# A late second gate vector, forward products of wmod, and Wout taken piece by piece

**Profile.** How to read it: one execution, slowest core, us unless ns; L and a number is a source line. 1 busy time by engine, 2 the same in 40 slices (tenths; PEclk the granted TensorE clock), 3 DMA queues, 4 the chain that set the end, 5 groups by cost and what they waited for, 6 DMA issues and landing times.

```text
span 1553.6 us, 23595 instructions; the slowest of 8 cores (1512.9 to 1553.6 us)
## 1 busy us (share of the span) xinstructions
PE 1267.8 (82%) x7555; PEld 617.3 (40%) x7555; DVE 665.5 (43%) x1724; ACT 434.6 (28%) x861; POOL 558.3 (36%) x614
## 2 busy tenths in 40 slices
PE   1327687989999999899893369999998999999995
PEld 0113343444444444444441134444444444454442
DVE  0103354666676666656656223323233333332331
ACT  1113244544455444554441001111111111111110
POOL 5000111221111222222123325665665666666651
PEclk9967898999999999999997679999999999999998
DMA  9998898998998988888779892289349528755522
GB/s 177 172 183 146 132 123 127 148 136 129 139 127 133 141 142 133 134 135 135 124 128 179 160 177 42 38 252 266 57 119 339 117 42 253 200 132 159 125 46 41
DMA packets 75606, 221.02 MB, mean 142 GB/s; under 512 B 41660, under 2 KB 42044, under 8 KB 64736
## 3 DMA queue, kind: packets, MB, share of 16 engines
q0 software_dynamic: 67712, 192.86, 70.1%
q1 hardware_dynamic: 7776, 26.65, 5.5%
HBM read 531.13 MB, written 88.67 MB: 399 GB/s over the span
## 4 chain that ended last, share of the span: by engine, by line
PE 51%; DMA 31%; issue 5%; DVE 5%; another core or an unknown queue 3%; POOL 3%; ACT 1%; DVEq 0%; POOLq 0%; ACTq 0%; SPq 0%
PE R L803 15%; DMA xres<-x 14%; PE R L572 10%; PE SB L829 8%; PE SA L829 8%; DMA y<-xres 6%; PE R L579 3%; DMA wqk<-w1b,widx 3%; DMA rg<-xrows,gidx 3%; PE T L547 2%; DMA wo<-wmod 2%; PE O L547 2%; DMA y<-yb,sidx 1%; POOL xres L390 1%
## 5 line engine op out<-in xcount | busy, mean ns | idle before, releaser
L993 ACT ACTIVATE he<-R 128x512 bf16<-128x512 f32 x156 | 90.6, 598 | 583.9 <-PE R L803 354.1
L398 POOL DMA_INDIRECT xrows<-row,posi x28 | 28.4, 1014 | 403.0 <-DVE posi L1160 387.8
L803 PE MATMUL R<-wqk,hT 128*128 128x512 bf16 x640 | 159.8, 392 | 13.6 <-DMA wqk<-w1b,widx 6.1
L572 PE MATMUL R<-wqk,hT 128*128 128x512 bf16 x512 | 133.2, 414 | 37.6 <-ACT kd L937 21.2
L1058 DVE TENSOR_SCALAR hT<-T,modc 128x128 bf16<-128x128 bf16 x440 | 115.9, 335 | 112.0 <-PE T L547 100.0
L803 PE MATMUL R<-wg,hT 128*128 128x512 bf16 x608 | 146.2, 382 | 1.9 <-issue 1.8
L572 PE MATMUL R<-wg,hT 128*128 128x512 bf16 x512 | 120.7, 385 | 19.1 <-DMA wg<-WgT 19.1
L572 PE MATMUL R<-wv,hT 128*128 128x512 bf16 x512 | 119.7, 382 | 16.1 <-DMA wv<-WvT 16.1
L1414 DVE SCALAR_TENSOR_TENSOR yb<-SA,gate,gbc 128x512 f32<-128x512 f32 x39 | 29.3, 751 | 226.9 <-PE SB L829 130.4
L579 PE MATMUL R<-wo,ogT 128*128 128x512 bf16 x496 | 116.0, 388 | 12.3 <-DMA wo<-WoutT 10.5
L829 PE MATMUL SA<-wv,heT 128*128 128x512 bf16 x320 | 121.3, 379 | 3.1 <-issue 1.6
(11 more groups left out here) (225 smaller groups left out, 1923.9 us busy)
## 6 DMA issues: line engine op xcount, KB each, us to landing
w1b<-w1t POOLq DMA_DIRECT2D x48, 512.0 KB
w2b<-w2t POOLq DMA_DIRECT2D x48, 512.0 KB
xln<-x SPq DMA_DIRECT2D x17, 512.0 KB, 4.2
xres<-x SPq DMA_DIRECT2D x15, 512.0 KB
y<-xres SPq DMA_DIRECT2D x15, 512.0 KB
wo<-wmod POOLq DMA_DIRECT2D x8, 768.0 KB, 84.8
wo<-wmod POOLq DMA_DIRECT2D x8, 512.0 KB, 23.3
wqk<-WqkT POOLq DMA_DIRECT2D x8, 512.0 KB, 45.5
```

The costliest lines, as they stand in the source:

```text
L572: mm = pe.matmul(bank, hT[:, k * 128:(k + 1) * 128], w[:, k * 2048 + off:k * 2048 + off + 512], start=(k == 0), stop=(k == 7))
L803: mm = pe.matmul(R[(4 * s + j) % 3], hT2[q][:, k * 128:(k + 1) * 128], w1q[q][:, w0:w0 + 512], start=(k == 0), stop=(k == 7))
L993: act.activation(out=he[s % 2][:, j * 512:(j + 1) * 512], in_=R[(4 * s + j) % 3], func=AF.Gelu).then_inc(a_he, 1)
```

**Starting point.**

| what | value |
|---|---|
| time, median of 3 (lowest to highest) | 1558.74 us (1552.82 to 1602.02) |
| the profiled execution: time, span of the slowest core | 1555.14 us, 1553.6 us |
| spans of all cores | 1512.9 to 1553.6 us |
| TensorE busy | 1267.8 us (82%) |
| VectorE, ScalarE, GpSimd busy | 665.5, 434.6, 558.3 us |
| chain that ended last | TensorE 51%, transfers 31% |

**Reference program.**

```python
mod = (silu(c) @ wmod).reshape(8, 6, 1, 1024)
sa, ca, ga, sb, cb, gb = mod[:, 0], ..., mod[:, 5]
ga = (2*(ga >= 0) - 1) * maximum(abs(ga), 0.25)      # gb likewise
h = layernorm(x) * (1 + ca) + sa
x = x + ga * attn(h)        # q, k, v, decay g; chunked gated linear attention, 4 heads;
                            # o * rsqrt(mean(o*o) + eps) * rms_w * silu(h @ Wg.T) @ Wout.T
h = layernorm(x) * (1 + cb) + sb
x = x + gb * ffn(h)         # router: top 2 of 8 experts, normalized;
                            # sum of gate_e * (gelu(h @ w1_e) @ w2_e)
```

**Change tried.** In iteration 0 the eight `mod2_piece` products stand earlier in TensorE's order, the first at the head of the iteration and the last ahead of the transposes of the rows. The first output product waits for each piece of Wout by itself and goes through the pieces in the order of their loading. The loads of wmod's last columns move from the end of attention to behind the first expert weights, into other memory; one block of the second slot's first weights is loaded ahead of the last two scatters, and the rows of slots 1 and 2 are gathered ahead of the other weight loads; the index gather for slot 2's first weights goes ahead of the second slot's second weights. The second gate vector is formed in slot 3 (`NRAW`). The results of slots 0 to 2 are evicted without it, GpSimd multiplies them by it later, and the adds of slots 0 to 5 are made two at a time after slots 3, 4 and 5.

```diff
+NRAW = 3
-        gbs, _ = at("gbs", 1024, F32, o_U + 8192)
+        gbs, _ = at("gbs", 1024, F32, o_U + 12288)
-        gate, geq, sidx = tab("gate", 4), tab("geq", 4), tab("sidx", 4, I32)
+        gate, geq, sidx = tab("gate", 8), tab("geq", 8), tab("sidx", 8, I32)
-        mst3 = [at("mst3%d" % k, 1024, BF16, o_U + k * 2048)[0] for k in range(8)]
+        mst3 = [at("mst3%d" % k, 1024, BF16, o_qe + k * 2048 if k < 3 else o_sg + 128 + (k - 3) * 2048)[0]
+                for k in range(8)]
 (GpSimd)
-                                in_=wo_d[w]).then_inc(d_wo, 16)
+                                in_=wo_d[w]).then_inc(d_wo[w], 16)
-                g.wait_ge(a_Sb, 8 * 15)
-                for k in range(8):
-                    g.dma_start(out=mst3[k],
-                                in_=wmod_d[k * 128:(k + 1) * 128, 5120:6144]).then_inc(d_m3, 16)
                 residual(15, 0)
                 scatter_rows(13)
+                g.wait_ge(t_g, 64)
+                first_w1(1, range(1))
                 residual(15, 1)
                 scatter_rows(14)
                 scatter_rows(15)
...
+                def add_rows(s):
+                    g.wait_ge(v_yb, 2 * s + 2)
+                    if s < NRAW:
+                        g.wait_ge(v_gbc, 4)
+                        g.tensor_tensor(out=yb[s], in0=yb[s], in1=gbc, op=ALU.mult).then_inc(p_gb, 1)
+                        g.wait_ge(p_gb, s + 1)
+                    if s > 0:
+                        g.wait_ge(d_sa[(s - 1) % 2], 16 * ((s - 1) // 2 + 1))
+                    g.indirect_dma_start(
+                        out=y_d, out_offset=bass.IndirectOffsetOnAxis(sidx[:, s % 8:s % 8 + 1], 0),
+                        in_=yb[s % 4], in_offset=None,
+                        compute_op=ALU.add).then_inc(d_sa[s % 2], 16)
                 gather_rows(0)
-                g.wait_ge(t_g, 64)
-                first_w1(1)
                 g.wait_ge(v_tab, 1)
                 gather_rows(1)
                 gather_rows(2)
-                first_w2(1)
+                first_w1(1, range(1, 4))
                 g.wait_ge(d_pre, 16 * 2 * NPRE)
                 for j in range(4):
                     g.wait_ge(t_w1, j + 1)
                     gather_w1(2, j)
+                first_w2(1)
+                for k in range(8):
+                    g.dma_start(out=mst3[k],
+                                in_=wmod_d[k * 128:(k + 1) * 128, 5120:6144]).then_inc(d_m3, 16)
...
-                    g.wait_ge(v_yb, 2 * s + 2)
-                    if s > 0: ...  (the add of slot s)
+                    for r in ((), (), (), (0, 1), (2, 3), (4, 5))[s] if s < 6 else (s,):
+                        add_rows(r)
 (TensorE)
-                def out_half(hf, bank):
-                    for k in range(16):
+                def out_half(hf, bank, first=False):
+                    for n in range(16):
+                        k = (n + 10) % 16
+                        if first and k % 2 == 0:
+                            pe.wait_ge(d_wo[k // 2], 16)
...
+                    if i == 0:
+                        mod2_piece(0)
                     if has(O): ...
-                            pe.wait_ge(d_wo, 128)
 (pieces 1 to 7: ahead of head 0; behind head 1; ahead of head 2; ahead of head 3;
  ahead of the first wv product; behind the third; behind the fourth)
-                pe.matmul(SA[:, 0:8], identb, zcols[:, 0:8], start=True, stop=False)
-                pe.wait_ge(d_m3, 128)  ...  (the 64 products of the gate vector)
+                        if s == NRAW:              (behind first_product(s + 1, 0))
+                            pe.wait_ge(v_yb, 2 * s)
+                            second_gates()
+                        if s == NRAW:              (behind first_product(s + 1, 3))
+                            spread_gates()
 (VectorE, slot s; clamp and spread diagonal behind the heT copies of slot NRAW)
+                    if s >= 4:
+                        ve.wait_ge(d_sa[s % 2], 16 * ((s - 4) // 2 + 1))
                     for hf in range(2):
+                        if s < NRAW:
+                            ve.tensor_single_scalar(out=yb[s][:, hf * 512:(hf + 1) * 512], in_=Y2[hf],
+                                                    scalar=gate[:, s:s + 1], op=ALU.mult).then_inc(v_yb, 1)
+                            continue
```

More of the change, by code:

```diff
@@ L100, in build_program @@
         v, _ = at("v", 2048, BF16)
-        sg, _ = at("sg", 2048, BF16)
+        sg, o_sg = at("sg", 2048, BF16)
         row0, _ = at("row0", ROW, BF16)
@@ L208, in build_program @@
         d_wg = sem("d_wg")
-        d_wo = sem("d_wo")
+        d_wo = [sem("d_wo%d" % k) for k in range(8)]
         d_rt = sem("d_rt")
@@ L302, in build_program @@
         p_z = sem("p_z")
+        p_gb = sem("p_gb")
         def has(c):
@@ L575, in project @@
                     return mm
-                def out_half(hf, bank):
-                    for k in range(16):
+                def out_half(hf, bank, first=False):
[3 more added lines that the diff above has]
+                            pe.wait_ge(d_wo[k // 2], 16)
                         mm = pe.matmul(bank, ogT[:, k * 128:(k + 1) * 128],
                                        wo[:, k * 1024 + hf * 512:k * 1024 + hf * 512 + 512],
-                                       start=(k == 0), stop=(k == 15))
+                                       start=(n == 0), stop=(n == 15))
                     mm.then_inc(t_out, 1)
@@ L592, in _ @@
                             pe.wait_ge(v_lg, O)
-                        out_half(0, R[0])
+                        out_half(0, R[0], O == 0)
                     if has(P):
@@ L624, in _ @@
                     if i == 0:
-                        mod2_piece(0)
+                        mod2_piece(1)
                     if has(G):
@@ L629, in _ @@
                     if i == 0:
-                        mod2_piece(1)
+                        mod2_piece(2)
                     if has(P):
@@ L649, in _ @@
                     if i == 0:
-                        mod2_piece(2)
+                        mod2_piece(3)
                     if has(G):
@@ L655, in _ @@
                         project(R[2], wqk, 1024).then_inc(t_k, 1)
+                    if i == 0:
+                        mod2_piece(4)
                     if has(G):
                         head(G, 3)
-                    if i == 0:
-                        mod2_piece(3)
                     if has(P):
@@ L664, in _ @@
                             pe.wait_ge(d_wv, 128)
+                        if i == 0:
+                            mod2_piece(5)
                         pe.wait_ge(v_qe, 2 * P + 2)
@@ L668, in _ @@
                         project(R[2], wv, 512).then_inc(t_v, 1)
-                        if i == 0:
-                            mod2_piece(4)
                         pe.wait_ge(v_hT, P + 1)
@@ L674, in _ @@
                         project(R[0], wv, 1024).then_inc(t_v, 1)
+                        if i == 0:
+                            mod2_piece(6)
                         pe.wait_ge(v_qeT, P + 1)
@@ L679, in _ @@
                     if i == 0:
-                        mod2_piece(5)
+                        mod2_piece(7)
                     if has(O):
@@ L699, in _ @@
                         project(R[0], wg, 512).then_inc(t_g, 1)
-                        if i == 0:
-                            mod2_piece(6)
                         pe.wait_ge(a_v, 4 * P + 4)
@@ L710, in _ @@
                         project(R[2], wg, 1536).then_inc(t_g, 1)
-                    if i == 0:
-                        mod2_piece(7)
                     if has(O):
@@ L816, in second_product @@
                         pe.wait_ge(v_yb, 2 * s)
-                    else:
+                    if s == NRAW:
                         pe.wait_ge(v_gbc, 4)
@@ L832, in second_product, with second_gates, spread_gates @@
                             mm.then_inc(t_w2, 1)
+                def second_gates():
+                    pe.matmul(SA[:, 0:8], identb, zcols[:, 0:8], start=True, stop=False)
+                    pe.wait_ge(d_m3, 128)
+                    for k in range(8):
+                        for cc in range(8):
+                            mm = pe.matmul(SA[:, cc:cc + 1], mst3[k][:, cc * 128:(cc + 1) * 128],
+                                           siluc[:, k:k + 1], start=False, stop=(k == 7 and cc == 7))
+                    mm.then_inc(t_m3, 1)
+                def spread_gates():
+                    pe.wait_ge(v_dgb, 1)
+                    for hf in range(2):
+                        pe.matmul(Y2[hf], onesf, gbs[:, hf * 512:(hf + 1) * 512],
+                                  start=True, stop=True).then_inc(t_gb, 1)
                 slot_transposes(0)
@@ L838, in _ @@
                 slot_transposes(1)
[L839 to L842, removed]
                 pe.wait_ge(v_og, 4 * NCH)
@@ L1374, in slot_meta @@
                     ve.wait_ge(d_row[s % 4], 16 * (s // 4 + 1))
[L1375 to L1378, removed]
```

(24 more changed lines are left out.)

**Predicted.** The prediction took TensorE to wait for transfers in iteration 0 and at the hand-over to the experts. It summed 1558.7 - 10 - 15 (23 won, 8 back) = 1534 us and forecast 1533 us, range 1516 to 1554.

**Effect.** Run time went up by 0.93%.

The changed kernel took 1583.09 us (median of 20 runs) where the kernel before took 1560.35 us; the ratio is 1.0093, 95% interval 1.0062 to 1.0124. It is slower by about 0.9%, and 1533 us had been forecast, with a range of 1516 to 1554.

What follows compares the result with a forecast made beforehand.

Steps and rivals of the forecast that it cites:

- strongest counter-case: Expert stage: held-back adds delay the weight gathers GpSimd issues; transfers shift without the total shrinking, time ends at 1560 us.
- 23 us: Hand-over to the experts: gain from one slot of products run earlier (about 15 us) and a filled gap (about 8).
- one slot of products run earlier: Hand-over to the experts: gate columns gate the fourth slot instead of the third, letting products run earlier, about 15 us.
- a filled gap: Hand-over to the experts: an earlier start of the next loads fills a gap of about 8 us.
- the gate columns hold up nothing ahead of the fourth slot: Hand-over to the experts: 2.1 MB, about 12 us, behind the second slot's weights gate the fourth slot instead of the third.
- 8 us back: Expert stage: gate products, two spreads of about 2 us each and two VectorE hand-overs, while TensorE is busy, cost 8 us.
- 10 us: Iteration 0: of 12 us from earlier Wout and its piece-by-piece use, 10 counted as kept through the following iterations.
- where 9 had been forecast: Iteration 0: with wmod's products moved forward, Wout lands about 9 us earlier.
- where 12 had been forecast: Iteration 0: Wout about 9 us earlier plus about 3.5 hidden in the first output half, given as 12 us.

**Why the prediction was wrong.**

The main cause of the slowdown is the held-back adds. With the second gate vector formed only in slot 3, the results of slots 0 to 2 wait for it, and the adds of slots 0 to 5 are made two at a time after slots 3, 4 and 5. GpSimd, which does this, also issues every gather of rows and weights, in order. Taking the hold-back out of the changed kernel, with its multiplications, brought it from 1.0107 (1.0050 to 1.0164) to 0.999 (0.9966 to 1.0014) of the kernel before in one comparison; putting it alone into the kernel before made that 1.0173 (1.0097 to 1.0250). Both ways that is 18 to 27 us. The median spans of cores 4 to 7 agree: taking it out saved 21 to 25 us on each of them, and putting it in cost 14 to 25. TensorE's waits for gathered rows around slots 8 to 12 sum to 17 to 29 us on these cores in every trace with the hold-back, and to 0 to 7 us in every trace without.

The adds explain the loss, and not the whole miss. Without them the kernel was where it had been before, not 25 us faster: the gain at the hand-over to the experts was mostly given back, and that of iteration 0 came, by the best estimate, to about half of what was counted.

- **"The held-back adds ... delay the weight gathers ... the time ends at 1560 us."** The prediction had this as its strongest counter-case, at no loss, and left the adds out of its sum, at nothing and without a reason. That is the step that failed. How little room GpSimd had could have been read from its timeline before: eight weight gathers of 1.0 us, one of rows of 1.0 and one add of 1.6 us, with 0.27 us behind each, are about 13.3 us, and a slot of TensorE's takes 15.15 us. By this estimate GpSimd is 88% occupied. In the changed kernel each held-back pair holds one add more, a wait of 3.1 to 5.5 us for the first add to land, and for slots 0 to 2 a multiplication of 2.4 to 2.9 us each. In the changed kernel the first pair took GpSimd 12.2 us (966.59 to 978.81) where one add takes 1.9; the next slot took it 23.4 us from rows to rows (978.81 to 1002.19) and the one after 20.2. That is 10.3 + 10.1 + 6.9 = 27 us too many, about 14 of them the three waits for an add and about 8 the three multiplications (no run separates the two), and GpSimd can win back only 1.9 us per slot. So the gather of slot 8's rows, issued 16.4 us ahead of its use before, came 1.0 us too late, and TensorE waited 24.5 us in slots 8 to 11 where it had waited 4.9. The view of its waits names nothing else there: it was the rows that came late, not the weights, which the prediction had named. The longest wait, 12.1 us at slot 11, is only in part a late issue: these rows were issued at 1049.03, 13.9 us before TensorE wanted them, and landed 26 us after their issue (16.8 and 21 us before).
- **Why the adds wait for one another.** The rows of two slots can hit the same token. The Trainium skill, "DMA: Bandwidth & Descriptors", section "Rules for kernel authors", says that a transfer that accumulates reads its destination and writes it later, and that another write landing in between is lost, so the earlier one's semaphore has to be waited for. The kernel waits as the page asks, at 3.1 to 5.5 us each in the trace; no run here tried the adds without the wait.
- **"23 us" won at the hand-over to the experts.** It was reached by another way, and then mostly lost. Slot 2's row transposes stood 63 us behind attention's last ranking before and 40 after, 23 us less. The prediction had put together one slot of products run earlier (15 us) and a filled gap (8 us). On core 5 slot 0 began 8.0 us earlier, since a wait of 14.8 us for the gate columns was gone and the one for its rows grew from 9.5 to 18.2 us; and slot 1 followed 13.4 us sooner, since its rows, waited for 13.6 us before, were gathered ahead of the weights; 1.5 us more came by slot 2. That both sums give 23 is luck. Then slot 3's rows were gathered behind the second slot's second weights and the gate columns, 6 MB as written; issued at 877.03 on core 5, they were used at 915.63, with TensorE idle for 22.7 us. At slot 3 only 8 us of the 23 were left. The prediction had the gate columns hold up nothing ahead of the fourth slot; the transposes of the fourth slot's rows stand ahead of the second slot's second product in TensorE's order. With those rows gathered early the fourth slot's first product waited instead, 10.6 us, for a gather that moves no data, and of 21 us won at the rows 8 were left at the end. The Trainium skill, "DMA: Bandwidth & Descriptors", section "SWDGE vs HWDGE vs iDMA", says that for the transfers GpSimd issues only one queue is allocated. The trace agrees: of the 10.73 MB that core 5 of the changed kernel moved from 855 to 935 us, 10.67 went through one software queue.
- **"8 us back" for the gate vector in the busy stage.** Right in size. The two slots around it took 17.0 and 21.5 us on core 5 (932.22 to 949.26 to 970.72) instead of 15.15 each: 8.2 us.
- **"10 us" kept from iteration 0.** Wout did land earlier and with this part alone the first output product started 7.6 us earlier in the median of cores 4 to 7, where 9 had been forecast. But chunk 1's residual sum waits for the load of its x, with the transfers 0.89 busy from 197 to 300 us while expert weights are being cast: on core 5 chunk 0's sum came 8.0 us earlier, where 12 had been forecast, chunk 1's only 3.1, and TensorE's wait behind it grew from 8.2 to 11.4 us. With the change to iteration 0 alone the kernel took 1.005 of the time before (0.9945 to 1.0155), and the median spans of cores 4 to 7 were 4 to 9 us shorter. On core 5 of the changed kernel 5.3 us reached the end of attention. A single trace can't size this: across the traces with this part the last ranking lay, in the median of cores 4 to 7, anywhere from 6 us earlier to 2.5 later than in the kernel before, and in one kernel without it 9 us later. An estimate of the term from the 5.3 us and the 4 to 9 us is about 5 us; that it was not 10 is likely and not shown.

Summed for core 5: 5.3 us won up to the last ranking, 7.6 kept at slot 3; 8.2 lost to the gate vector and 1.4 in the slot behind the long wait (915.63 to 932.22, 16.6 us); then 24 us lost by slot 12, 19.6 of them in longer waits for rows and the rest in a stretch whose granted clock was 0.84 (1001 to 1075 us) where it had been 1.00 (1004 to 1054 us before): the transposes behind each wait took 1.01 us instead of 0.61. That leaves the core about 20 us later, and its span was 19.2 us longer. From slot 12 to the end both kernels take about 450 us, and nothing is won back. Beside the forecast: 5.3 won instead of 10, 7.6 instead of 23, about 10 given back instead of 8, and 24 lost to the adds instead of nothing.

**What to carry to other kernels.**

Before work is moved onto an in-order engine that also issues transfers, add up its time per round from the trace, issue times and waits included, and compare it with the pace of the engine that bounds the stage: at 13.3 of 15.15 us there are 1.9 us per round to catch up with, and a burst of 27 us cost 24. The slack that counts is how long ahead of its use a transfer is issued: the 16.4 us that the rows had here were used up in three slots. And where one queue carries everything, a large transfer moved behind the critical ones stands ahead of the next small one, so follow the queue past the transfers that the change names.

**What was not expected of the hardware.**

An indirect gather whose indices are all out of range moves nothing, and still its semaphore came only when the 6 MB ahead of it in the queue had landed: 10.6 us of TensorE's time for slot 3's unchanged weights. And a part that started the first output product 7.6 us earlier left only half a us at the last ranking, 650 us later (medians of cores 4 to 7 with this part alone), and no gain that the kernel's time shows (1.005, 0.9945 to 1.0155).
